# Pair 1's steps with both units of scores and all looks together ahead of the value products, and a packed output projection, in a three-layer Perceiver block

**Trace summary.** The page is one execution under the profiler, slowest core; times in us unless marked ns, Lnnn a source line. Parts: engine busy times, 40 slices in busy tenths (PEclk is TensorE's granted clock), DMA queues, the critical chain, the costliest instruction groups (busy, mean ns, idle before and its releaser), DMA issues.

```text
span 419.8 us, 9164 instructions
## 1 busy us (share of the span) xinstructions
PE 409.2 (97%) x3633; PEld 333.1 (79%) x3633; DVE 325.6 (78%) x603; ACT 238.5 (57%) x457; POOL 177.2 (42%) x110
## 2 busy tenths in 40 slices
PE   8999999999999999999999999999899999999997
PEld 7787776666678778776666766677699999999997
DVE  5687678888877688668997777547469899998883
ACT  5666464554545545544554766426567947767650
POOL 1565007888584665547889688606000000000000
PEclk9999999999999999999999999999999999999999
DMA  8972000000000000010000000699004626660000
GB/s 276 244 246 72 0 2 2 2 2 2 1 2 2 2 2 0 2 52 2 0 2 2 2 2 2 216 334 344 6 2 142 212 74 213 214 215 1 2 2 25
DMA packets 18938, 30.64 MB, mean 73 GB/s; under 512 B 2448, under 2 KB 14992, under 8 KB 18896
## 3 DMA queue, kind: packets, MB, share of 16 engines
q1 hardware_dynamic: 18768, 29.79, 21.7%
q0 software_dynamic: 128, 0.26, 0.3%
HBM read 29.79 MB, written 0.26 MB: 72 GB/s over the span
## 4 chain that ended last, share of the span: by engine, by line
PE 90%; DVE 4%; ACT 2%; POOL 1%; issue 1%; DMA 1%; DVEq 0%; POOLq 0%; ACTq 0%
PE bank L1417 15%; PE bank L1402 12%; PE bank L1304 11%; PE bank L1284 7%; PE bank L1645 6%; PE bank L1650 6%; PE bank L1646 6%; PE bank L1314 4%; PE bank L1668 3%; PE bank L1667 3%; PE bank L1670 3%; PE bank L1291 2%; PE bank L1509 1%; ACT v L684 1%; PE bank L1615 1%
## 5 line engine op out<-in xcount | busy, mean ns | idle before, releaser
L936 DVE TENSOR_REDUCE mx<-bank 128x1 f32<-128x512 f32 (+1 forms) x144 | 87.6, 659 | 20.3 <-PE bank L1314 20.0
L989 DVE TENSOR_TENSOR ering<-bank,mb 128x512 f32<-128x512 f32 (+1 forms) x128 | 79.4, 664 | 20.9 <-PE bank L1402 16.2
L738 ACT ACTIVATE ering<-ering 128x512 f32<-128x512 f32 (+1 forms) x128 | 74.3, 614 | 22.7 <-DVE ering L989 22.7
L598 POOL TENSOR_TENSOR esum<-esum,ering 128x1024 f32<-128x1024 f32 (+1 forms) x32 | 74.4, 2325 | 15.4 <-ACT ering L738 12.8
L598 POOL TENSOR_TENSOR esum_odd<-esum_odd,ering 128x1024 f32<-128x1024 f32 (+1 forms) x26 | 61.0, 2348 | 24.2 <-ACT ering L738 22.8
L1417 PE MATMUL bank<-ering,v 128*64 128x256 f32 (+1 forms) x560 | 69.1, 386 | 0.0
L1402 PE MATMUL bank<-qh,ks 64*128 64x256 f32 (+1 forms) x560 | 63.4, 286 | 0.9 <-DVE ering L989 0.8
L690 ACT ACTIVATE ks<-bank 128x512 fp32r<-128x512 f32 (+1 forms) x36 | 20.7, 576 | 67.2 <-PE bank L1304 67.1
L1417 PEld LDWEIGHTS bank<-ering,v 128*64 128x64 f32 (+1 forms) x560 | 36.8, 136 | 23.5 <-issue 5.7
L1402 PEld LDWEIGHTS bank<-qh,ks 64*128 64x128 f32 (+1 forms) x560 | 48.0, 184 | 9.3 <-issue 7.9
L1645 PE MATMUL bank<-xh,gu_l 128*128 128x256 f32 x180 | 47.2, 284 | 0.0
(11 more groups left out here) (220 smaller groups left out, 875.9 us busy)
## 6 DMA issues: line engine op xcount, KB each, us to landing
wgu<-exp_wgu SPq DMA_DIRECT2D x8, 1408.0 KB, 6.3
wd<-exp_wd SPq DMA_DIRECT2D x8, 640.0 KB, 7.3
wdt_s<-wdT SPq DMA_DIRECT2D x3, 1024.0 KB, 8.4
raw<-ctxT SPq DMA_DIRECT2D x3, 512.0 KB, 5.6
wgu<-base_wgu SPq DMA_DIRECT2D x1, 1408.0 KB, 6.2
wd<-exp_wd SPq DMA_DIRECT2D x16, 64.0 KB, 7.2
raw<-ctxT SPq DMA_DIRECT2D x6, 128.0 KB, 6.3
wd<-base_wd SPq DMA_DIRECT2D x1, 640.0 KB, 9.2
```

What stands on the lines that cost most here:

```text
L598: pool.tensor_tensor(acc_e, acc_e, ering[n % RING][0:r, :, part, :], ALU.add).then_inc(summed, 1)
L738: act.activation(e, e, ACT.Exp, scale=XD ** -0.5).then_inc(e_ready, 1)
L936: dve.tensor_reduce(mx[:, k, c:c + 1], bank_at["look", p, c, k][:, 0:keys_of(c)], AX_X, ALU.max).then_inc(pr_max, 1)
L989: dve.tensor_tensor(ering[u % RING][0:r, h, 0:n, :], bank_at["scores", u, h][0:r, 0:n * T].rearrange("p (n t) -> p n t", n=n), top_of, ALU ...
```

**Old kernel.**

| | us |
|---|---|
| median of 3 runs | 422.62 (421.77 to 422.87) |
| profiled execution: time, span | 421.57, 419.8 |
| TensorE busy over the span | 409.2 (97%) |
| VectorE, ScalarE, GpSimd busy | 325.6, 238.5, 177.2 |
| 10.5 to 51.6, first keys and values: TensorE busy | 39.74 of 41.10 |
| 125.6 to 171.3, steps 3 to 8 of pair 1: TensorE busy | 45.70 of 45.70 |
| the same stretch: VectorE, ScalarE, GpSimd busy | 36.20, 23.59, 27.52 |
| 266.0 to 308.0, second layer: TensorE busy | 38.97 of 42.00 |
| granted clock of TensorE | 1.00 in each stretch |

**Computes.**

```python
x = x + xattn(layernorm(x), ctx)      # 8 heads x 64, keys = 4096 context + 64 prompt + 256 image
x = x + attn(layernorm(x))            # 16 heads x 16, causal, latent projections, y @ Wc at the end
x = x + ffn(layernorm(x))             # base MLP and 8 experts, top 2 of them weighted

# xattn
k = ctx @ w_k; v = ctx @ w_v
sim = einsum('bhid,bhjd->bhij', q, k) * SCALE
out = einsum('bhij,bhjd->bhid', softmax(sim), v).reshape(b, n, 512) @ w_out + b_out
# attn, its end
y = einsum('bhqk,bhkd->bhqd', att, v).transpose(0, 2, 1, 3).reshape(b, t, 256)
return y @ Wc
```

**Patch.** In the steps with values of pair 1, TensorE issues both units of scores, then all four looks, then the value products of the chunk before; VectorE and ScalarE take the two units in a row. In step 2 the denominators of pair 0 stand ahead of the scores. The terms of the projected values go term by term over both groups. The weights of keys and values arrive in two parts each, the first for pair 0 (keys) and for pairs 0 and 1 (values), the second later, with their split into two float32r parts moved behind chunks 2 and 3. In the self attention the heads are packed two to 32 rows before they are turned back, so that the output projection has two blocks of 128 rows in place of four half-empty ones. The third normalisation is done tile by tile, and what follows it is turned and split by token tile.

```diff
--- before.py
+++ after.py
...
+def together(p, g):
+
+    return p == 1 and new_values(p, g) is not None
...
+                if together(p, g):
+                    if g == 2:
+                        takes(("den", p - 1), den_kept, p)
+                    for u in (p * NU + 2 * g, p * NU + 2 * g + 1):
+                        takes_scores(u)
+                    for qt in range(2):
+                        takes_looks(p + 1, next_chunk(g), qt)
+                    continue
...
+        TURNED = ((0, 0, CC), (1, 0, 1), (1, 1, CC))
+
+        def turned_bank(i, a, b):
+
+            return XT[i][:, a * P:b * P].rearrange("p (c k) -> p c k", c=b - a)
+
+        def turned_part(to, i, a, b):
+
+            tt = tile_order(2)[i]
+            return to[:, a:b, tt * P:(tt + 1) * P]
...
-            sp.dma_start(wraw[:, 0:2, :], w_k).then_inc(kw_in, 16)
+            sp.dma_start(wraw[:, 0:2, 0:P], w_k[:, :, 0:P]).then_inc(kw_in, 16)
             context_in(0)
-            sp.dma_start(wraw[:, 2:4, :], w_v).then_inc(vw_in, 16)
+            sp.dma_start(wraw[:, 2:4, 0:256], w_v[:, :, 0:256]).then_inc(vw_in, 16)
             sp.wait_ge(kw_in, 16)
             context_in(1)
             sp.wait_ge(raw_in[0], 48)
             context_in(2)
+            sp.dma_start(wraw[:, 0:2, P:512], w_k[:, :, P:512]).then_inc(kw_later, 16)
+            context_in(3)
+            sp.dma_start(wraw[:, 2:4, 256:512], w_v[:, :, 256:512]).then_inc(vw_later, 16)
...
-            pool.wait_ge(wc_zero, 1)
-            for r in range(4):
-                pool.dma_start(wc[32 * r:32 * r + AD, :, :],
-                               w_c.rearrange("(g r d) c -> r d g c", g=AG, r=4)[r]).then_inc(wc_in, 16)
+            pool.dma_start(wc[:, :, :], w_c).then_inc(wc_in, 16)
...
             for c in range(NCH):
-                if c == 0:
-                    keys_hi(0, c)
-                elif c + 1 < NCH:
-                    context_hi(c + 1)
-                if c == 2:
+                keys_hi(0, c)
+                if c == 1:
                     queries_hi(1)
-                if c:
-                    keys_hi(0, c)
                 values_out(0, 2 * c)
                 values_out(0, 2 * c + 1)
+                if c + 2 < NCH:
+                    context_hi(c + 2)
+                if c in (2, 3):
+                    weights_hi(c - 2, True)
...
-                    if u:
+                    if u and not together(*before(p, g)):
                         exp_unit(u - 1)
...
                     exp_unit(u)
                     if g == 2 and p:
                         den_out_of_bank(p - 1)
+                    if together(p, g):
+                        exp_unit(u + 1)
...
             ln_root(2)
-            for ct in range(CC):
-                act.wait_ge(xt_done, 2 * CC + ct + 1)
-                act.activation(xh[:, ct, :], XT[ct][:, 0:T], ACT.Copy).then_inc(xh_ready, 1)
+            for i, a, b in TURNED:
+                act.wait_ge(xt_done, 2 * CC + i + 1)
+                act.activation(turned_part(xh, i, a, b), turned_bank(i, a, b), ACT.Copy).then_inc(xh_ready, 1)
             load_table(ACT.Silu)
-            for ct in range(CC):
-                act.wait_ge(xl_ready, ct + 1)
-                xt_copy(2, ct, xnT)
+            for i in range(TT):
+                act.wait_ge(xl_ready, i + 1)
+                act.activation(turned_part(xnT, i, 0, CC), turned_bank(i, 0, CC), ACT.Copy).then_inc(xt_ready, 1)
...
+                if c in (3, 4):
+                    weights_lo(c - 3, True)
...
                         sub_unit(u)
+                    if together(p, g):
+                        sub_unit(u + 1)
                     if ahead and not (p and g == 0):
                         look_max(p + 1, next_chunk(g), 0)
                         look_max(p + 1, next_chunk(g), 1)
...
-                    sub_unit(u + 1)
+                    if not together(p, g):
+                        sub_unit(u + 1)
...
-                heads = yt[:, qt, :, 0:AD]
-                link(dve.tensor_tensor(heads, heads, rdy[:, qt, :].rearrange("p (b j) -> p b j", j=1).broadcast_to([P, 16, AD]), ALU.mult))
-                dve.transpose(y2[:, qt, :, :].rearrange("p g q -> p (g q)"), yt[:, qt, :, :].rearrange("p b j -> p (b j)")).then_inc(y2_ready, 1)
+                heads = yt[:, qt, :, 0:AD].rearrange("p (a b k) d -> p b a k d", a=2, b=2)
+                sums = rdy[:, qt, :].rearrange("p (a b k j) -> p b a k j", a=2, b=2, j=1).broadcast_to([P, 2, 2, 4, AD])
+                beside = yc[:, qt, :, :].rearrange("p (a k) (b d) -> p b a k d", a=2, b=2)
+                dve.tensor_tensor(beside[:, 0], heads[:, 0], sums[:, 0], ALU.mult).then_inc(beside_ready, 1)
+                link(dve.tensor_tensor(beside[:, 1], heads[:, 1], sums[:, 1], ALU.mult))
+                dve.wait_ge(beside_ready, i + 1)
...
-            layernorm(2, xs, xn, added=(bank[O2[0]], bank[O2[1]]), added_done=o2_done)
-            dve.wait_ge(xh_ready, 1)
-            dve.tensor_tensor(xl[:, 0, :], XT[0][:, 0:T], xh[:, 0, :].bitcast(F32), ALU.subtract).then_inc(xl_ready, 1)
-            dve.wait_ge(xh_ready, 2)
-            dve.tensor_tensor(xl[:, 1, :], XT[1][:, 0:T], xh[:, 1, :].bitcast(F32), ALU.subtract).then_inc(xl_ready, 1)
+            for i, tt in enumerate(tile_order(2)):
+                dve.wait_ge(o2_done, i + 1)
+                link(dve.tensor_tensor(xs[:, tt, :], bank[O2[tt]][:, 0:C], xs[:, tt, :], ALU.add))
+                link(dve.bn_stats(st[:, tt, :], xs[:, tt, :]))
+                dve.bn_aggr(ag[:, tt, :], st[:, tt, :]).then_inc(ln_ready, 1)
+                dve.wait_ge(sd_ready, TT * 2 + i + 1)
+                link(dve.reciprocal(rs[:, tt:tt + 1], sd[:, tt:tt + 1]))
+                dve.tensor_scalar(xn[:, tt, :], xs[:, tt, :], ag[:, tt, 0:1], rs[:, tt:tt + 1],
+                                  ALU.subtract, ALU.mult).then_inc(xn_ready, 1)
+            for i in range(TT):
+                dve.wait_ge(xh_ready, (1, len(TURNED))[i])
+                dve.tensor_tensor(turned_part(xl, i, 0, CC), turned_bank(i, 0, CC), turned_part(xh, i, 0, CC).bitcast(F32),
+                                  ALU.subtract).then_inc(xl_ready, 1)
 
...
-                for g in pair:
-                    a, b = VG[g]
-                    ps = bank_free("values", half, g)
-                    terms = ((c1h, wv1h), (c1h, wv1l), (c1l, wv1h), (cr, wvrh), (cr, wvrl))[:5 if whole else 4]
-                    for jt in range(a, b):
-                        r = rows_of(jt)
-                        keys = slice(jt * P, jt * P + r)
-                        o = ps[0:r, (jt - a) * 256:(jt - a) * 256 + 256]
-                        for t, (s, w) in enumerate(terms):
-                            ins = mm(o, s[:, keys], w[:, cols], start=(t == 0 and (whole or jt == a)), stop=(t == 4))
-                    if whole:
-                        ins.then_inc(vp_done, 1)
+                to = [bank_free("values", half, g) for g in pair]
+                terms = ((c1h, wv1h), (c1l, wv1h), (cr, wvrh), (c1h, wv1l), (cr, wvrl))
+                for t, (s, w) in enumerate(terms):
+                    if half == 0 and c == 0:
+                        pe.wait_ge(*((whi, 3), (whi, 3), (whi, 4), (wlo, 3), (wlo, 4))[t])
+                    if t == 4 and not whole:
+                        continue
+                    for g, ps in zip(pair, to):
+                        a, b = VG[g]
+                        for jt in range(a, b):
+                            r = rows_of(jt)
+                            keys = slice(jt * P, jt * P + r)
+                            ins = mm(ps[0:r, (jt - a) * 256:(jt - a) * 256 + 256], s[:, keys], w[:, cols],
+                                     start=(t == 0 and jt == a), stop=(t == 4 and jt == b - 1))
...
-                terms = ((wk1h, c1h), (wk1h, c1l), (wk1l, c1h), (wkrh, cr), (wkrl, cr))
+                terms = ((wk1h, c1h), (wk1l, c1h), (wk1h, c1l), (wkrh, cr), (wkrl, cr))
                 for t, (s, m) in enumerate(terms):
+                    if p == 0 and c == 0:
+                        pe.wait_ge(*((chi, 1), (wlo, 1), (c1lo, 1), (crlo_v, 1), (wlo, 2))[t])
...
+                    if together(p, g):
+                        if g == 2:
+                            spread_den(p - 1)
+                        scores(u)
+                        scores(u + 1)
+                        looks(p + 1, next_chunk(g), 0)
+                        looks(p + 1, next_chunk(g), 1)
+                        attend_chunk(*before(p, g))
+                        continue
...
-            pe.wait_ge(wc_in, 64)
+            pe.wait_ge(wc_in, 16)
             for i, tt in enumerate(tile_order(2)):
                 pe.wait_ge(y2_ready, i + 1)
-                for g in range(AG):
-                    ins = mm(bank[O2[tt]][:, 0:C], y2[:, tt, g, :], wc[:, g, :], start=(g == 0), stop=(g == AG - 1))
+                for g in range(AG // 2):
```

(94 more changed lines are left out.)

**Effect.** The edit hardly moved the run time (+0.44%).

| | before | changed |
|---|---|---|
| median | 422.87 us (421.77 to 423.44, 5 runs) | 424.58 us (424.28 to 425.5, 5 runs) |
| ratio | | 1.0044, 95% interval 1.0028 to 1.006 |
| profiled execution: time, span | 421.57, 419.8 | 425.38, 422.9 |
| TensorE busy over the span | 409.2 | 408.9 |
| mean granted clock of the profiled execution | 1.00 | 0.996 |

The changed kernel is slower by 0.44%, with a little less work on TensorE.

The account below looks back on a forecast made before the run. TensorE was taken to bound the kernel where the change acts. Pair 1's steps -0.7, step 2's wait +1.3, output projection -0.3 and start 0 gave +0.3 us, about 422.8, taken as 422.7 us; range 421.4 to 423.9 us.

Parts of the forecast that it names:

- no change: Whole kernel: a time within 0.3% of the kernel before, chance 0.61; faster had 0.22, slower 0.17.
- Other steps get their banks in time: Pair 1's steps with values other than step 2: TensorE finds its PSUM banks free, so no wait was added.
- minus 0.7 us over seven steps: Pair 1's seven steps: joining looks and scores saves about 0.1 us a step, minus 0.7 us together.
- One change of tile shape less: Pair 1's steps, between value products and scores: one change of tile shape goes, about 0.1 us saved each step.
- The wait for the denominator's copy: Pair 1, step 2: third look waits for ScalarE to free the denominator's bank behind the exponentials, about 1.3 us, once.
- The second layer: Output projection and third normalisation: narrower transposes save some 0.13 us a tile, the projection halves; together minus 0.3 us.
- The start: Kernel start: query projection and copies out of banks hold TensorE, not weights; splitting the weight loads gives 0.
- strongest way to slower: Chunks 2 to 4: deferred weights delay GpSimd's context parts, step 2's wait reaches 2 us: 424.3 us; slower had chance 0.17.

**Why the prediction was wrong.**

**The main cause.** The changed kernel took 424.58 us where 422.7 was forecast in a range up to 423.9, and it was slower by 0.44% where no change was the likeliest case. The cause is the new order in pair 1. It sends all four looks (the rough scores for the next pair) directly behind both units of scores, to PSUM banks that other engines have not read yet, and TensorE, the bound, stands still for them. Between the two traces pair 1 grew by 2.81 us. With the old order alone put back, everything else of the change kept, pair 1 was as long as before and the kernel took 422.19 us (lowest 421.38, against 424.28 for the changed kernel).

**"Other steps get their banks in time": the step that failed.** The prediction gave only step 2 a wait, and let the other steps with values go without one. Seven banks rotate, and a step with values takes eleven, so the fourth look gets the bank of the first unit's scores. In step 4 VectorE starts on it at 140.13, and ScalarE takes the result at 140.86; TensorE is through with the second unit's scores and the first two looks at about 140.79 (140.55 and 0.24 for two looks side by side). The second pair's weights were loaded at 140.94, right behind the subtraction's end, 0.51 us after those of the first pair. The four looks took 0.84 us; four looks whose banks are free took 0.56 us elsewhere in the kernel before (23.26 to 23.82), so the wait is about 0.28 us, an estimate from these rows. In step 8, whose second unit is a short one, TensorE came earlier: 0.40 us of the wait show as idle time, and the step lost 0.44. So the forecast of minus 0.7 us over seven steps was plus 1.32: 0.44 in steps 3 to 7 (7.75 us a step in place of 7.67), 0.44 in step 8, and 0.44 in step 2 beside the wait that was foreseen there. With the second pair of looks moved behind the value products, where 1.9 us of work covers the subtraction, the steps took 7.67 us again and the kernel 421.86 us.

**One change of tile shape less: the right sign, half the size.** The prediction took 0.1 us a step for it, from the looks behind the value products alone (two products 0.34 us where one alone takes 0.24). There is as much again at the other end: both units of scores together take 1.43 us, where the two apart took 0.71 and 0.80, 0.08 us saved, and four looks with free banks take 0.56, where the two pairs took 0.66. That is 0.18 us a step (an estimate from these rows), of which the wait of 0.28 us left nothing: 7.67 - 0.18 + 0.28 is 7.77, and 7.75 was measured. The Trainium skill, page "TensorEngine Tiling (Array Packing)", section "Key Properties", says that a change of the tiling mode drains TensorE. The traces agree, with about 0.1 us on either side of the value products.

**The wait for the denominator's copy: found, and only a little too small.** The prediction said 1.3 us, once, in step 2, because ScalarE copies the denominator out of its bank behind the first unit's exponentials. It was 1.51 us. With the copy alone put ahead of them step 2 took 1.49 us less, and the kernel 422.91 us. What was left out of the sum is the rest of this step, 0.44 us. Of it 0.18 us falls on the looks, as in the other steps. The rest lies where the denominator's products now stand, between values and scores, and no longer beside the value products, which have their tile shape: two more changes of shape, which the prediction put at nothing.

**The second layer: the right sign, too small.** Minus 0.3 us was forecast. From the first transpose of the heads to the experts' first product the trace shows 8.97 us after 9.46: minus 0.49, and minus 0.65 in an execution at full clock (8.81). A further 0.27 us came ahead of that: before, the first score products waited 0.25 us for ScalarE's copy of the turned keys, and now they don't (1.00 us from the start of the projection ahead of them in place of 1.27). Why that copy comes earlier is open. It does so in the kernel with the old order too.

**The clock: not in the sum at all.** The packed output projection has 4 matmul records a tile where it had 8, and around it and the third normalisation TensorE now idles 1.35, 0.70, 0.55 and 0.48 us (before, 1.55 and 0.18). In the profiled execution its clock then ran at 1.2 GHz from about 309.3 to 312.7 us, under the experts' first products, and that took back about 1.05 us. All 28 runs of the kernel before on the experiments' chip had a mean clock of 0.999 or more; 21 of 36 runs of the changed kernel and of the copies of it that keep these idle times had 0.996 or less. That the fall comes with the change is shown by these counts. Which of the idle times brings it is not: with those around the third normalisation filled by dummy products, six of seven runs kept 1.00 and the median fell by 0.3 us, but in two other traces with the same second layer (old order put back; second looks moved) the clock fell at about 302.6 and 303.0, ahead of the third normalisation's transposes. The Trainium skill, page "TensorE: Matmul & The Clock Gate", section "Part 1: The HAM clock gate", says that K, the number of clock pulses let through of every eight, is only ever 4 or 8. The trace agrees: 0.50 or 1.00 in each stretch, but for those in which it changes.

**The start: 0 forecast, 0.07 measured, with some luck.** In the changed trace the query projection starts 0.29 us earlier (6.90 for 7.19) and the last full chunk's keys 0.24 us earlier (48.15 for 48.39). A new wait of 0.43 us for ScalarE's copy of values, at 51.79, took that back, and the keys of step 2 in pair 1 start 0.07 us later. The prediction's strongest way to slower, later context parts from the deferred weights, did not happen: in chunks 2 to 4 the keys start 0.3 us earlier than before. That it named 424.3 us, close to what was measured, is chance.

**The sum as measured**, for the profiled executions: +0.07 up to pair 1, +1.93 in step 2, +0.88 in steps 3 to 8, -0.34 up to the heads' transposes, -0.49 up to the experts, +1.05 behind: +3.1 us. Without the last term it is +2.1, as in the two runs with an undisturbed clock (spans of 421.9 and 422.0 us, 424.28 and 424.35 us of time). The medians moved by 1.7 us only. Three differences lie between: the kernel before was profiled 1.3 us below its median (421.57, 422.87), the changed kernel's median run lost 0.2 to 0.3 us by its clock where the profiled one lost 1, and the time outside the span grew by 0.6 us. Neither the first nor the last of them was traced to a cause. The forecast itself was taken a little low: 422.62 and the prediction's +0.3 are 422.9, not 422.7.

**What to carry to other kernels.**

Where banks rotate in a fixed order, write down for each taker of a step who frees its bank and how long after the bound engine's last use; here a reorder that saved 0.18 us a step was lost to a wait of about 0.28 us that no list of waits showed, only the gap between two loads of weights. Put work that needs fresh banks behind the longest stretch that needs none (here the value products, 1.9 us). When work is taken away from TensorE in a chain of small steps on other engines, look at the granted clock of the stretch that follows, in several runs.

**What was not expected of the hardware.**

The same program lost clock in some executions and not in others. With the old order in pair 1 three of ten runs had a mean clock of 1.00, seven 0.995 or 0.996, and two of these seven were as fast as the undisturbed ones (spans of 419.2 us, the others 420.4 or 420.5). In the profiled execution, one of those two, the low clock lay between 302.6 and 306.0 us, under the output projection's end and dummy products, where TensorE waits for VectorE anyhow: from the heads' first transpose to the experts' first product it took 9.03 us, where an execution at full clock took 8.81, so half the clock for some 3 us cost 0.2 us. Under the experts' first products a fall as long cost about 1 us in the changed kernel. The longest that a trace shows, from 303 to 314 us (second looks moved behind the value products), cost 3 us: a span of 422.3 us, where the same program took 419.3 at full clock.

The kernel before varied more at full clock than the changed ones: 419.7 to 422.6 us of span in 28 runs, against 419.0 to 419.2 in the three full-clock runs with the old order put back and 421.8 to 422.1 in six with the idle times filled. What in the change removed that spread is not shown.
